# First keys, norm and queries of the masked attention inside the experts' stage

## What was changed

The stage `project_queries` is gone. The first two context halves and wk are loaded and split beside the experts' last unit; TensorE makes the first eight keys while the last results are stored and read back; the norm of x, its turning and the queries follow in the same stage. The inverse root of the norm is made on VectorE by a bit-level first guess and three Newton steps in place of ScalarE's root. The tensors of the masked attention get fixed places in SBUF (class `Ahead`) beside the experts' tensors, and the experts' weights are kept in halves. The masked attention begins with its first values. The diff, cut to its core:

```diff
+        w_hi, w_lo = [[None, None] for _ in range(3)], [[None, None] for _ in range(3)]
+        for half in range(2):
+            for i in (0, 1):
+                w_hi[i][half] = m.sb(f"w_hi{i}_{half}", [P, KT, D], F32R)
+            for i in (0, 1):
+                w_lo[i][half] = m.sb(f"w_lo{i}_{half}", [P, KT, D], F32R)
+            w_hi[2][half], w_lo[2][half] = m.sb(f"w_hi2_{half}", [P, KT, D], F32R), m.sb(f"w_lo2_{half}", [P, KT, D], F32R)
...
-                eng.dma_start(raw[c][:, t, :], results[at:at + P, :]).then_inc(gathered[t], 16)
+                eng.dma_start(ahead.result[c][:, t, :], results[at:at + P, :]).then_inc(gathered[t], 16)
...
-            sp.wait_ge(w_ready, len(mats))
+
+            sp.wait_ge(w_ready, len(mats) - 2)
+            for i in range(2):
+                load_half(sp, 0, i, ahead.raw_T, ahead.ctxT, ahead.T_loaded)
+            sp.dma_start(ahead.raw_w[:, :, :], ahead.wk).then_inc(wk_loaded, 16)
+            ahead.load_mask(sp, 0)
+            for to, of in ahead.biases[0:2]:
+                sp.dma_start(to, of).then_inc(bias_loaded, 16)
+            for i in range(2, 8):
+                sp.wait_ge(ahead.T_ready, i - 1)
+                load_half(sp, 0, i, ahead.raw_T, ahead.ctxT, ahead.T_loaded)
+                if i == 3:
+                    sp.wait_ge(wk_ready, 1)
+                    sp.dma_start(ahead.raw_w[:, :, :], ahead.wq).then_inc(wq_loaded, 16)
             load_results(sp, 0)
+            sp.wait_ge(down_done, UNITS)
+            sp.dma_start(*ahead.biases[2]).then_inc(bias_loaded, 16)
+            sp.wait_ge(wq_ready, 1)
+            sp.dma_start(ahead.raw_w[:, :, :], ahead.wv).then_inc(wv_loaded, 16)
...
+                if u == UNITS - 1:
+                    act.wait_ge(wk_loaded, 16)
+                    act.wait_ge(w_ready, len(mats) - 1)
+                    act.activation(ahead.wk_hi[:, :, :], ahead.raw_w[:, :, :], ACT.Copy).then_inc(wk_hi_ready, 1)
...
+            act.wait_ge(w_ready, len(mats))
+            act.wait_ge(up3_done, UNITS - 1)
+            split_T(0, 1)
             outputs(UNITS - 1)
-            act.wait_ge(w_ready, len(mats))
+            split_T(2, 3)
+            act.wait_ge(wq_loaded, 16)
+            act.activation(ahead.wq_hi[:, :, :], ahead.raw_w[:, :, :], ACT.Copy).then_inc(wq_hi_ready, 1)
+            act.wait_ge(bias_loaded, 32)
+            key(0)
+            key(1)
+            split_T(4, 5)
             load_results(act, 1)
+            key(2)
+            key(3)
+            split_T(6, 7)
+            for i in range(4, 8):
+                key(i)
+            for t in range(NT):
+                act.wait_ge(xn_turned, t + 1)
+                act.activation(xT_hi[:, :, t * P:t * P + P], ps_turned[t].rearrange("p (k c) -> p k c", c=P), ACT.Copy).then_inc(xT_hi_ready, 1)
+            act.wait_ge(wv_loaded, 16)
+            act.activation(ahead.wv_hi[:, :, :], ahead.raw_w[:, :, :], ACT.Copy).then_inc(wv_hi_ready, 1)
...
+                if u == UNITS - 1:
+                    pool.wait_ge(wk_hi_ready, 1)
+                    pool.wait_ge(w_ready, len(mats))
+                    pool.tensor_tensor(ahead.wk_lo[:, :, :], ahead.raw_w[:, :, :], as_f32(ahead.wk_hi[:, :, :]), ALU.subtract).then_inc(wk_ready, 1)
             store_rows(UNITS - 1)
+            pool.wait_ge(wq_hi_ready, 1)
+            pool.tensor_tensor(ahead.wq_lo[:, :, :], ahead.raw_w[:, :, :], as_f32(ahead.wq_hi[:, :, :]), ALU.subtract).then_inc(wq_ready, 1)
+            ahead.make_neg(pool, 0)
+            pool.wait_ge(wv_hi_ready, 1)
+            pool.wait_ge(xn_ready, NT)
+            pool.tensor_tensor(ahead.wv_lo[:, :, :], ahead.raw_w[:, :, :], as_f32(ahead.wv_hi[:, :, :]), ALU.subtract).then_inc(wv_ready, 1)
...
+                    if i == 0:
+                        dve.wait_ge(down_done, UNITS - 1)
+                        dve.wait_ge(up3_done, UNITS)
+                    dve.tensor_tensor(ahead.T_lo[:, :, cols], ahead.raw_T[:, i % 2, :, 0:cols.stop - cols.start],
+                                      as_f32(ahead.T_hi[:, :, cols]), ALU.subtract).then_inc(ahead.T_ready, 1)
...
+            split_T(*range(8))
             dve.wait_ge(x_shared, NT)
             for t in range(NT):
                 dve.wait_ge(gathered[t], 32)
-                dve.scalar_tensor_tensor(out=x[:, t, :], in0=raw[0][:, t, :], scalar=part[:, 0, t:t + 1], in1=x[:, t, :],
+                dve.scalar_tensor_tensor(out=x[:, t, :], in0=ahead.result[0][:, t, :], scalar=part[:, 0, t:t + 1], in1=x[:, t, :],
                                          op0=ALU.mult, op1=ALU.add).then_inc(x_first, 1)
                 dve.wait_ge(x_first, t + 1)
-                dve.scalar_tensor_tensor(out=x[:, t, :], in0=raw[1][:, t, :], scalar=part[:, 1, t:t + 1], in1=x[:, t, :],
+                dve.scalar_tensor_tensor(out=x[:, t, :], in0=ahead.result[1][:, t, :], scalar=part[:, 1, t:t + 1], in1=x[:, t, :],
                                          op0=ALU.mult, op1=ALU.add).then_inc(x_ready, 1)
+                if t:
+                    statistics(t - 1)
+            statistics(NT - 1)
+            dve.wait_ge(stats_ready, NT)
+            for t in range(NT):
+                dve.bn_aggr(mv[:, t, :], stats[:, t, :]).then_inc(mv_ready, 1)
+
+            dve.wait_ge(mv_ready, NT)
+            dve.tensor_scalar(var[:, :], mv[:, :, 1], EPS, None, ALU.add).then_inc(newton_steps, 1)
+            dve.wait_ge(newton_steps, 1)
+            dve.tensor_scalar(rstd[:, :].bitcast(I32), var[:, :].bitcast(I32), -0.5, LN_ROOT_BITS, ALU.mult, ALU.add).then_inc(newton_steps, 1)
+            for i in range(3):
+                dve.wait_ge(newton_steps, 3 * i + 2)
+                dve.tensor_tensor(newton[:, :], rstd[:, :], rstd[:, :], ALU.mult).then_inc(newton_steps, 1)
+                dve.wait_ge(newton_steps, 3 * i + 3)
+                dve.scalar_tensor_tensor(out=newton[:, :], in0=newton[:, :], scalar=-0.5, in1=var[:, :],
+                                         op0=ALU.mult, op1=ALU.mult).then_inc(newton_steps, 1)
+                dve.wait_ge(newton_steps, 3 * i + 4)
+                dve.scalar_tensor_tensor(out=rstd[:, :], in0=newton[:, :], scalar=1.5, in1=rstd[:, :],
+                                         op0=ALU.add, op1=ALU.mult).then_inc(newton_steps, 1)
+            dve.wait_ge(newton_steps, 11)
+            for t in range(NT):
+                dve.tensor_scalar(rows[:, 0, t, 0:D], x[:, t, :], mv[:, t, 0:1], rstd[:, t:t + 1], ALU.subtract, ALU.mult).then_inc(xn_ready, 1)
+            for t in range(NT):
+                dve.wait_ge(xT_hi_ready, t + 1)
+                dve.tensor_tensor(xT_lo[:, :, t * P:t * P + P], ps_turned[t].rearrange("p (k c) -> p k c", c=P),
+                                  as_f32(xT_hi[:, :, t * P:t * P + P]), ALU.subtract).then_inc(xT_ready, 1)
+            dve.wait_ge(bias_loaded, 16 * 3)
+            for g in range(NG):
+                dve.wait_ge(q_done, g + 1)
+                dve.tensor_scalar(ahead.q[:, g, :], ps_q[g], ahead.bq[:, g:g + 1], 1.0 / sqrt(DH), ALU.add, ALU.mult).then_inc(q_ready, 1)
...
+            pe.wait_ge(wk_ready, 1)
+            for i in range(8):
+                c, a = i // 2, i % 2
+                if a == 0:
+                    pe.wait_ge(ahead.T_ready, 2 * c + 2)
+                if i >= 3:
+                    pe.wait_ge(ahead.k_ready, i - 2)
+                cols, of = slice(P * a, P * a + P), slice(CH0[c], CH0[c] + CHW[c])
+                for k in range(KT):
+                    for n, (w, t) in enumerate(three(ahead.wk_hi[:, k, cols], ahead.wk_lo[:, k, cols], ahead.T_hi[:, k, of], ahead.T_lo[:, k, of])):
+                        mm = pe.matmul(ps_ring[i % 3][:, 0:CHW[c]], w, t, start=(k == 0 and n == 0), stop=(k == KT - 1 and n == 2))
+                mm.then_inc(ahead.k_done, 1)
+            for t in range(NT):
+                turn_normed(t)
+            pe.wait_ge(wq_ready, 1)
+            pe.wait_ge(xT_ready, NT)
+            pe.wait_ge(ahead.k_ready, 8)
+            pe.wait_ge(y_ready, UNITS - SHARED)
+            for g in range(NG):
+                cols = slice(P * g, P * g + P)
+                for k in range(KT):
+                    for n, (w, v) in enumerate(three(ahead.wq_hi[:, k, cols], ahead.wq_lo[:, k, cols], xT_hi[:, k, :], xT_lo[:, k, :])):
+                        mm = pe.matmul(ps_q[g], w, v, start=(k == 0 and n == 0), stop=(k == KT - 1 and n == 2))
+                mm.then_inc(q_done, 1)
...
-        order = [("k", 0, 0, c, a) for c in range(4) for a in range(2)]
+        order = []
...
-            load_mask(0)
-            for i in range(2, 8):
-                load_T(0, i)
             load_gain(0)
...
-            for i in range(4):
-                split_T(0, 2 * i, 2 * i + 1)
-            for i in range(8):
-                key(0, 0, i)
...
-            split_T(0, *range(8))
...
-            for i in range(8):
-                key(0, 0, i)
...
+class Ahead:
+    def __init__(self, nc, m, a):
```

(124 more changed lines are left out.)

46 lines of the change are left out of this document (3 added, 43 removed).

## The program it belongs to

```python
# third: eight experts and one shared, top 2 of the router
x = x + ffn(layernorm(x))        # y = sum of c[e] * (silu(x@W1+B1) * (x@W3+B3)) @ W2 + B2
# fourth: 16 heads of 32, context of 8 x 1601 x 512
q = layernorm(x) @ wq + bq ; k = ctx @ wk + bk ; v = ctx @ wv + bv
logits = q k^T / sqrt(32) + (1 - mask) * -1e9
x = x + ((softmax(logits) * group_prob) @ v) @ wo + bo
```

## The kernel as it stood

| what | value |
|---|---|
| time, median of 3 runs (lowest, highest) | 1751.05 us (1749.43, 1754.14) |
| time of the profiled execution | 1751.02 us |
| its span in the trace | 1749.3 us |
| busy: TensorE, VectorE, ScalarE, GpSimd | 91%, 55%, 38%, 17% |
| mean granted TensorE clock of the profiled execution | 0.955 |

### One profiled run, no edit

How to read it: one execution, slowest core, us unless ns; L and a number is a source line. 1 busy time by engine, 2 the same in 40 slices (tenths; PEclk the granted TensorE clock), 3 DMA queues, 4 the chain that set the end, 5 groups by cost and what they waited for, 6 DMA issues and landing times. The chain is left out here.

```text
span 1749.3 us, 31353 instructions
## 1 busy us (share of the span) xinstructions
PE 1593.4 (91%) x13061; PEld 1248.7 (71%) x13061; DVE 956.2 (55%) x1738; ACT 672.0 (38%) x1006; POOL 293.7 (17%) x220
## 2 busy tenths in 40 slices
PE   6997868999559999999999999999997999997898
PEld 4454646888447888878788887878785777786565
DVE  3234565888433646556454655555475755353755
ACT  2223342777232343425333443524243323222553
POOL 0003113244220000000000000000000524223552
PEclk9998988999779999999999999999998999999899
DMA  9965034899341221303121130302102221212530
GB/s 347 375 218 190 13 147 161 324 363 364 133 132 25 58 57 30 85 1 86 29 68 48 38 77 18 96 2 76 44 1 90 109 80 71 100 37 70 172 115 25
DMA packets 92170, 195.83 MB, mean 112 GB/s; under 512 B 11495, under 2 KB 46951, under 8 KB 83710
## 3 DMA queue, kind: packets, MB, share of 16 engines
q1 hardware_dynamic: 88414, 182.63, 32.0%
q0 software_dynamic: 3040, 10.15, 1.5%
q10 hardware_dynamic: 576, 1.05, 0.2%
HBM read 182.61 MB, written 11.20 MB: 111 GB/s over the span
## 5 line engine op out<-in xcount | busy, mean ns | idle before, releaser
L1814 PE MATMUL cross_ps_r<-cross_T_hi,kv_wk_hi 128*128 128x400 f32 (+1 forms) x512 | 185.4, 362 | 14.8 <-ACT cross_keys L1610 9.5
L1701 DVE CUSTOM_DVE_ANT_0 cross_pr<-cross_ps_s,cross_mask 128x400 f32<-128x400 f32 (+2 forms) x256 | 134.5, 571 | 87.5 <-PE cross_ps_s L1834 87.1
L1814 PE MATMUL cross_ps_r<-cross_T_lo,kv_wk_hi 128*128 128x400 f32 (+1 forms) x512 | 178.4, 348 | 0.0
L1814 PE MATMUL cross_ps_r<-cross_T_hi,kv_wk_lo 128*128 128x400 f32 (+1 forms) x512 | 178.1, 348 | 0.0
L1823 PE MATMUL cross_ps_r<-kv_wv_hi,cross_T_hi 128*128 128x512 f32 (+1 forms) x416 | 170.1, 409 | 0.0
L1823 PE MATMUL cross_ps_r<-kv_wv_lo,cross_T_hi 128*128 128x512 f32 (+1 forms) x416 | 163.9, 394 | 0.0
L1823 PE MATMUL cross_ps_r<-kv_wv_hi,cross_T_lo 128*128 128x512 f32 (+1 forms) x416 | 163.7, 394 | 0.0
L1610 ACT ACTIVATE cross_keys<-cross_ps_r,cross_bk 128x400 f32<-128x400 f32 (+1 forms) x128 | 76.1, 596 | 226.9 <-PE cross_ps_r L1814 226.9
L1629 ACT ACTIVATE cross_pT<-cross_ps_r 128x512 f32<-128x512 f32 (+1 forms) x184 | 88.6, 514 | 161.4 <-PE cross_ps_r L1846 160.8
L1691 DVE TENSOR_TENSOR cross_vals<-cross_ps_r,cross_bv 128x512 f32<-128x512 f32 (+1 forms) x104 | 71.7, 690 | 143.9 <-PE cross_ps_r L1823 141.1
L1592 POOL TENSOR_SCALAR cross_mask<-cross_mask 128x1601 f32<-128x1601 int32 x8 | 18.0, 2249 | 711.9 <-DMA cross_mask<-in_mask 711.9
(11 more groups left out here) (350 smaller groups left out, 3207.6 us busy)
## 6 DMA issues: line engine op xcount, KB each, us to landing
moe_raw<-in_w SPq DMA_DIRECT2D x48, 1024.0 KB, 7.2
ctx_raw_T<-in_ctxT SPq DMA_DIRECT2D x24, 1024.0 KB, 14.2
kv_raw_T<-in_ctxT SPq DMA_DIRECT2D x48, 400.0 KB, 4.4
ctx_rows_first<-in_ctxN SPq DMA_DIRECT2D x8, 1024.0 KB, 9.7
att_raw_v<-in_a_wv SPq DMA_DIRECT2D x8, 1024.0 KB
att_raw_o<-in_a_wo SPq DMA_DIRECT2D x16, 512.0 KB, 4.2
kv_raw_T<-in_ctxT SPq DMA_DIRECT2D x16, 402.0 KB, 7.0
cross_mask<-in_mask SPq DMA_DIRECT2D x16, 400.2 KB, 4.9
```

The lines of the kernel that those rows point to most:

```text
L1701: dve.tensor_tensor_reduce(pr[:, h, cols], ps_s[:, h, 0:CHV[c]], neg[:, cols], 1.0, LOW, ALU.add, ALU.max, cmax[:, h, c:c + 1]).then_inc(m ...
L1814: mm = pe.matmul(ps_r[:, at, 0:CHW[c]], w, t, start=(k == 0 and n == 0), stop=(k == KT - 1 and n == 2))
```

## A guess before measuring

The chain from the experts' last product to the first masked-attention values was taken to bound the kernel. Values starting near 513.5 us instead of 538.4 us, 25 us earlier, with 2 us for crowded queues, gave 1728 us; range 1716 to 1739 us.

## Timing with the edit

Change in run time: -1.5%.

The kernel took 1726.59 us (median of 4 runs, 1723.18 to 1730.46) against 1752.6 us before; the ratio is 0.9851, with a 95% interval of 0.9821 to 0.9881. The profiled execution took 1727.13 us with a span of 1725.4 us, 23.9 us less than before. The whole gain was there when the masked attention began: its first values start at 515.0 us instead of 538.4 us, 23.4 us earlier.

A forecast was written before the change was run, and what follows sets the result against it.

The forecast's parts named there:

- the line of waits: Last product to first values, 80.3 us: results' way 29.3, queries 13.8, first keys 37.2 us; the change takes out the keys.
- VectorE's order, all splits ahead of the sum, sets the new stage: On VectorE all eight context splits stand ahead of the sum of the results, which so starts 16 us later than 466.4 us.
- The first two splits end near 457.6 us, the last near 481 to 482 us, at 7.6 us a pair: Context splits on VectorE: three later pairs come through two buffers, a half landing in 4.7 us, about 7.6 us a pair.
- GpSimd's 4.5 us on wk: GpSimd splits wk ahead of the last store, 4.5 us, delaying the results by about 1.3 us; VectorE is later anyhow.
- 15 us from the sum to the turned norm: Sum to turned norm, Newton steps included: 15 us instead of 18.6 us, ending at 497 us.
- Queries 13.8 us, mostly from the low clock again: Queries on TensorE after the turned norm: 13.8 us, mostly from the low clock again, ending at 511 us.
- 2.5 us for reading out and border: Between queries and first values: eviction and border add 2.5 us, so values start near 513.5 us.
- Slower, if the last unit waited behind the split of wk: ScalarE's last unit 14 us late, then keys, norm, queries in series: values at 543.5 us, time 1756 us; chance slower 0.03.
- a reserve of 2 us: An allowance of 2 us for crowded queues, included in the expected 1728 us.

## Review

### Why the prediction was right

The prediction was 1728 us (1716 to 1739), the time 1726.6 us. The main cause of the outcome is the one it named: the first keys of the masked attention, with the loads and splits of their context, left the line of waits that joins the experts' last product to the attention's first values, and run while the results travel. With the splits and keys alone put back behind the queries, and all else of the change kept, the kernel took 1754.79 us, as long as before (ratio 1.0016), and its first values started at 540.1 us instead of 515.0 us. What else the change does is worth less, but not nothing: in that kernel the sum began 4.5 us later than before the change and was then held for 5.1 us beside GpSimd's work, and yet the first values came only 1.7 us later, which leaves some 8 us (an estimate) to the rest of the change.

Step by step, in time from the experts' last product to the first values; the kernel before, its last product and its last query read out:

```profile
457.88 0.40 PE L1320 MATMUL moe_ps_y<-moe_bias,moe_picks 128*128 128x512 f32 x1
...
501.19 0.75 DVE L1452 TENSOR_SCALAR cross_q<-pq_ps,cross_bq 128x512 f32<-128x512 f32 x1 [1.97 <-PE pq_ps L1443]
```

| piece | before, us | after, us | difference |
|---|---|---|---|
| last product to first sum | 8.1 | 26.8 | +18.7 |
| first sum to turned norm | 18.6 | 16.5 | -2.1 |
| turned norm to last query read out | 16.9 | 12.4 | -4.5 |
| last query to first values | 36.5 | 1.6 | -34.9 |
| all | 80.1 | 57.3 | -22.8 |

- *VectorE's order, all splits ahead of the sum, sets the new stage.* Right in part. The sum started at 484.54 us, right behind the last split, and TensorE had idled 6.5 us after its last key when the normed x came. But SyncE's order bound almost as late: the results were read back behind the last context half, whose buffer a split has to free, and the first of them landed near 483.4 us. So VectorE's order held the sum only about 1.2 us longer than the order of the loads would have. With both orders changed, the read-back ahead of the last four halves and the sum ahead of their splits, the sum started at 471.46 us.
- *The first two splits end near 457.6 us, the last near 481 to 482 us, at 7.6 us a pair.* They ended near 461.4 us and at 484.62 us. The two sizes in it were both off, in opposite directions. A half landed in 3.7 us by the median, not 4.7 us. But three splits were held up beside GpSimd's work on wk, wq and the mask: three together took 7.38 us and two 5.96 us, 8.4 us more than at 0.99 us each, and the next loads wait for them. With wk and wq split on VectorE, and the mask scaled after the sixth split, no split took over 1.005 us and the sum started about 6 us earlier in the stage. The prediction counted GpSimd's 4.5 us on wk only as a delay of the last store (1.3 us forecast; the store began 3.0 us behind the last product instead of 1.4 us). That the same work would hold VectorE was the step that was missed.
- *15 us from the sum to the turned norm.* 16.5 us.
- *Queries 13.8 us, mostly from the low clock again.* 11.5 us. The mean granted clock was 0.54 while x was turned (495 to 500 us, behind 6.5 us of idling), but 1.00 when the queries started at 501.1 us. In the kernel before, TensorE had stood for some 6 us between the turning and the queries, waiting for the low part of wq, and ran the queries at a mean of 0.80; now that part was ready at 475.8 us, and the queries followed 1.5 us behind the turning. The prediction had also read the clock too low: means of 0.77 and 0.80, as it had them for most of TensorE's work there, are no "mostly" of the lower level, which shows as 0.50 in the trace of that kernel (470 to 490 us); by a mean of 0.80 it held for about two fifths of the time.
- *2.5 us for reading out and border.* 2.4 us.
- *Slower, if the last unit waited behind the split of wk.* It didn't come to pass: wk was split by 449.2 us, and the last unit's hidden values came at 453.1 us.

So the total was met partly by luck, as errors offset each other: some 3 us too little for the splits and 1.5 us for the norm against 2.3 us too much for the queries and a reserve of 2 us.

### What to carry to other kernels

When work moves into another engine's idle time, write down the order of each engine's program: the place of the moved work in the queues (here eight splits ahead of a sum on VectorE, and their loads ahead of the results on SyncE) decides what the new chain waits for. Moving the sum forward doesn't help by itself when the deferred pieces free the buffers of the next loads: with the results and the sum ahead of the last four splits the first values came 2.5 us later and the kernel was 7 us slower. And ask what a second elementwise engine reads at the same moment: an instruction that is off the path can hold one that is on it.

### What the runs showed of the hardware

VectorE's subtraction of two SBUF operands (128 x 800) takes 0.99 us alone. Beside a GpSimd subtraction of 4.56 us that by the records began some 0.1 us after it, it took 5.57 us and ended 0.9 us after GpSimd did: it was held for the whole of the other instruction, not slowed. Another, begun 1.7 us into GpSimd's 4.55 us, took about 3.7 us and again ended some 0.8 us behind it. With the splits put back behind the queries it was the sum, also with two SBUF inputs, that took 4.73 us instead of 0.75 us beside GpSimd's split of wq. The trace counts the held time as busy. The Trainium skill says in *SBUF — State Buffer*, section "SBUF: two separate sides", that the port pair which the two engines share is "an **exclusive lock**, not a bandwidth split", kept to the end of an instruction, and that a VectorE operation with two SBUF inputs can meet it. The trace agrees: each held operation ended less than 1 us after GpSimd's. GpSimd's scaling of the mask, with one input, was part of it too: the split beside it took about 2.3 us, and the scaling itself 2.16 us, against 1.55 us where no split ran beside it. An operation with its tensor operand in PSUM wasn't held: a query was read out in the usual 0.75 us at 504.33 us, in the midst of GpSimd's low part of wv (502.24 to 506.85 us).
